# Heads taken in pairs on the two row halves of TensorE, and their value products in one piece, in the third phase of a four-phase transformer kernel

**Profile.** How to read it: one execution, slowest core, us unless ns; L and a number is a source line. 1 busy time by engine, 2 the same in 40 slices (tenths; PEclk the granted TensorE clock), 3 DMA queues, 4 the chain that set the end, 5 groups by cost and what they waited for, 6 DMA issues and landing times. The chain is left out here.

```text
span 2553.8 us, 43849 instructions
## 1 busy us (share of the span) xinstructions
PE 2215.7 (87%) x13121; PEld 1126.4 (44%) x13121; DVE 1927.2 (75%) x3685; ACT 1455.3 (57%) x3027; POOL 1359.5 (53%) x1250
## 2 busy tenths in 40 slices
PE   5778787689999999999999999947999999999848
PEld 2444444234444444444444444423555555555334
DVE  4888788487887787787877877757888888878373
ACT  3444443266676666666666666612666666666521
POOL 6899997365555566655556665122444444444320
PEclk8898899599999999999999999968999999999969
DMA  3000000000000000000000000002111111111062
GB/s 78 1 0 0 0 0 1 14 1 1 0 0 0 0 0 0 0 0 0 0 0 0 0 0 1 1 16 61 56 49 49 55 43 58 40 58 41 4 247 83
DMA packets 69160, 61.11 MB, mean 24 GB/s; under 512 B 10305, under 2 KB 60609, under 8 KB 69089
## 3 DMA queue, kind: packets, MB, share of 16 engines
q1 hardware_dynamic: 67936, 59.43, 7.5%
q10 hardware_dynamic: 1152, 0.79, 0.2%
HBM read 42.62 MB, written 17.56 MB: 24 GB/s over the span
## 5 line engine op out<-in xcount | busy, mean ns | idle before, releaser
L678 POOL TENSOR_TENSOR b_vprod<-b_xvg,b_wv 128x2560 f32<-128x2560 f32 x62 | 277.8, 4481 | 453.5 <-DVE b_wv L933 451.0
L725 ACT ACTIVATE b_probT<-banks 128x512 f32<-128x512 f32 x512 | 306.1, 598 | 324.0 <-PE banks L814 323.6
L1571 DVE TENSOR_REDUCE c_nmax<-banks 128x1 f32<-128x512 f32 (+3 forms) x1024 | 426.4, 479 | 75.1 <-PE banks L1459 72.9
L904 DVE TENSOR_REDUCE b_nmax<-banks 128x2 f32<-128x1024 f32 x256 | 312.2, 1220 | 192.1 <-PE banks L804 186.9
L714 ACT ACTIVATE b_prob<-banks,b_nmax 128x512 f32<-128x512 f32 x512 | 352.6, 689 | 18.6 <-DVE b_nmax L904 17.6
L814 PEld LDWEIGHTS banks<-ident,b_prob 128*128 128x128 f32 x2048 | 229.5, 141 | 263.2 <-issue 187.6
L814 PE MATMUL banks<-ident,b_prob 128*128 128x128 f32 x2048 | 313.4, 280 | 7.1 <-ACT b_prob L714 2.6
L1330 POOL TENSOR_SCALAR_AFFINE_SELECT c_ex<-c_ex 128x384 f32<-128x384 f32 x256 | 133.6, 522 | 331.9 <-ACT c_ex L1379 331.1
L825 PE MATMUL banks<-b_probT,b_v 128*64 128x512 f32 x1024 | 277.3, 620 | 30.6 <-issue 21.8
L804 PE MATMUL banks<-b_k,b_q 64*128 64x512 f32 x1024 | 292.2, 648 | 3.5 <-ACT b_prob L714 2.8
L1377 ACT ACTIVATE c_ex<-banks 128x512 f32<-128x512 f32 x256 | 152.9, 597 | 180.7 <-PE banks L1480 177.3
(11 more groups left out here) (233 smaller groups left out, 4046.9 us busy)
## 6 DMA issues: line engine op xcount, KB each, us to landing
d_w<-in_L_ffn_w SPq DMA_DIRECT2D x16, 1024.0 KB, 14.4
c_stack<-c_parts SPq DMA_DIRECT2D x192, 64.0 KB, 1.9
c_k<-c_stack SPq DMA_DIRECT2D x64, 96.0 KB
c_qx<-c_stack SPq DMA_DIRECT2D x128, 48.0 KB
c_k<-c_stack SPq DMA_DIRECT2D x128, 48.0 KB
x<-in_L_attn_x SPq DMA_DIRECT2D x16, 256.0 KB, 2.8
out<-x SPq DMA_DIRECT2D x16, 256.0 KB, 3.2
c_qx<-c_shifts SPq DMA_DIRECT2D x128, 6.0 KB
```

The source lines that it names most:

```text
L678: own.only(nc.gpsimd.tensor_tensor(vprod[:, :, :, :], xvg[:, i, 0:VC].rearrange("p (a e k) -> p a e k", a=1, e=E).to_broadcast([P, H, E, DH]),
L725: nc.scalar.activation(probT[:, hh, i, :], PS[:, TURN + hh, :], ACT.Copy).then_inc(turned_taken, 1)
L904: nc.vector.tensor_reduce(nmax[:, pr % 2, i, :], PS[:, 2 * (i % 2):2 * (i % 2) + 2, :], AX.X, ALU.max, negate=True).then_inc(max_ready, 1)
L1571: nc.vector.tensor_reduce(nmax[:, hf, i, hh:hh + 1], PS[:, bank, c0:c0 + (i + 1) * P], AX.X, ALU.max, negate=True).then_inc(max_done, 1)
```

**Old kernel.**

| | before |
|---|---|
| time, median of 3 (lowest to highest) | 2559.74 us (2557.78 to 2561.01) |
| profiled execution: its time, its span | 2555.55 us, 2553.8 us |
| granted TensorE clock, whole span | 0.944 |
| 1700 to 2300 us of the span: TensorE busy | 557.66 us of 600, granted clock 0.96 |
| the same stretch: VectorE, ScalarE, GpSimd busy | 480.78, 357.22, 230.68 us |

**Computes.**

```python
# b, t, c = 16, 512, 128;  h = 16 heads;  hd = 8
q3 = (x @ wq).reshape(b, t, h, 3).transpose(0, 2, 1, 3)
k3 = (x @ wk).reshape(b, t, h, 3).transpose(0, 2, 1, 3)
v = (x @ wv).reshape(b, t, h, hd).transpose(0, 2, 1, 3)
q_on_dir = jnp.einsum('bhtd,hd->bht', q3, head_dirs)
k_on_dir = jnp.einsum('bhtd,hd->bht', k3, head_dirs)
dot_scores = jnp.einsum('bhtd,bhsd->bhts', q3, k3) * scale
geo_bias = q_on_dir[..., :, None] * k_on_dir[..., None, :]
scores = jnp.where(causal, dot_scores + geo_bias, -jnp.inf)
attn = jax.nn.softmax(scores, axis=-1)
out = jnp.einsum('bhts,bhsd->bhtd', attn, v)
return out.transpose(0, 2, 1, 3).reshape(b, t, c) @ wo
```

**Modification.** Two heads lie on row halves (rows 0 and 64), and a product reads 24 or 27 rows of its half; keys are held once, not twice. First scores of a pair go into two pairs of banks in turn, in three fills; the mask is added by two products per tile and head, of 64 rows each. One reduction takes the maxima of both heads. Second scores have two banks, one for each head, filled three times per pair, and five exponentials take them. The value products of four heads run in one piece behind every second pair. The four value projections share one use, and one subtraction moves from VectorE to GpSimd.

```diff
-    GR = 32
+    GR = 64
-    S1A, S1B, S1C, S2A, OUTB, MISC = 0, 1, 2, 3, 6, 7
+    S1, S2, OUTB, MISC = 0, 4, 6, 7
+    FILLS, SECONDS = 3 * PAIRS, 6 * PAIRS
 # ScalarE
+            def exps(b, p):
+                if p % 2 == 0 and not (isinstance(b, int) and b == 0 and p < PAIRS // 2):
+                    act.wait_ge(in_out, b * GROUPS + p // 2 - 1)
+                e = 2 * p % HALF
+                n = b * SECONDS + 6 * p
+                for i in range(4):
+                    lo = BANK * (i // 2)
+                    act.wait_ge(in_second, n + i + 1)
+                    nc.scalar.activation(ex[:, e + i % 2, lo:lo + BANK], PS[:, S2 + i % 2, :],
+                                         ACT.Exp).then_inc(exp_done, 1)
+                act.wait_ge(in_second, n + 6)
+                nc.scalar.activation(ex[:, e:e + 2, 2 * BANK:EX], PS[:, S2:S2 + 2, 0:EX - 2 * BANK],
+                                     ACT.Exp).then_inc(exp_done, 2)
 # TensorE
+            def fill(b, p, i, par):
...
+                if not (isinstance(b, int) and b == 0 and p == 0 and i < 2):
+                    pe.wait_ge(max_done, n - 1)
+                buf = S1 + 2 * ((3 * p + i) % 2)
+                tiles = (((3, 0),), ((2, 0),), ((1, 0), (0, 3 * P)))[i]
+                for at, (t, c0) in enumerate(tiles):
+                    for e in range(2):
+                        rows = slice(e * GR, e * GR + ROWS)
+                        nc.tensor.matmul(PS[:, buf + e, c0:c0 + (t + 1) * P], q[rows, par, p, t * P:(t + 1) * P],
+                                         k[rows, par, p, 0:(t + 1) * P], start=(at == 0), stop=False,
+                                         skip_group_check=True)
+                for t, c0 in tiles:
+                    for a in range(2):
+                        for e in range(2):
+                            rows = slice(e * GR, (e + 1) * GR)
+                            last = nc.tensor.matmul(PS[:, buf + e, c0 + t * P:c0 + (t + 1) * P], pick[rows, a, :],
+                                                    mask_ts[rows, a, :], start=False, stop=(a == 1),
+                                                    skip_group_check=True)
+                last.then_inc(in_first, 1)
+            def second(b, p, i, par):
...
+                    pe.wait_ge(exp_done, n - 1)
+                e = i % 2
+                rows = slice(e * GR, e * GR + SHIFTED)
+                for at, (j, c0) in enumerate((((0, 0),), ((1, 0), (3, 3 * P)), ((2, 0),))[i // 2]):
+                    last = nc.tensor.matmul(PS[:, S2 + e, c0:c0 + S - j * P], k[rows, par, p, j * P:(j + 1) * P],
+                                            q[rows, par, p, j * P:S], start=(at == 0), stop=True,
+                                            skip_group_check=True)
+                last.then_inc(in_second, 1)
+                for p in range(PAIRS):
...
+                        fill(n + 1, p, 2, nxt)
+                        second(n, p, 0, par)
+                        second(n, p, 1, par)
+                    ahead(p, 0)          # fill 0 of the next pair
+                        second(n, p, 2, par)
+                        second(n, p, 3, par)
+                    ahead(p, 1)          # fill 1 of the next pair
+                        second(n, p, 4, par)
+                        second(n, p, 5, par)
+                    # a use, then the 16 value products of four heads where p is even, then a use
 # VectorE
+            def largest(b, p, i):
...
+                    last = nc.vector.tensor_reduce(nmax[:, hf, t, hh:hh + 2], PS[:, buf:buf + 2, c0:c0 + (t + 1) * P],
+                                                   AX.X, ALU.max, negate=True)
```

More of the change, by code:

```diff
@@ L1110, in phase_geometric_attention, with put @@
     ROWS = len(TERMS) * D
-    GR = 32
-    NG = P // GR
+    SHIFTED = ROWS + 3
+    GR = 64
     HALF = H // 2
-    SL = NG
-    VW = 32
+    PAIRS = H // 2
+    SETS = H // 2
+    NG, VW = 4, 32
+    GROUPS = H // NG
     EX = T * (T + 1) // 2 * P
     NEG = -1e30
-    S1A, S1B, S1C, S2A, OUTB, MISC = 0, 1, 2, 3, 6, 7
+    S1, S2, OUTB, MISC = 0, 4, 6, 7
+    FILLS, SECONDS = 3 * PAIRS, 6 * PAIRS
     BF16 = mybir.dt.bfloat16
     def plan(n):
[L1124 to L1128, removed]
+        us = [[] for _ in range(2 * PAIRS)]
+        def put(p, late, name):
+            us[2 * p + late].append(name)
         if 0 <= n < B:
-            put(c1=0, back0=10, back1=14)
+            put(0, 1, "c1")
+            put(4, 0, "back0")
+            put(6, 0, "back1")
         if 1 <= n <= B:
-            put(back2=1, back3=5, turn=6, out=7)
+            put(0, 0, "back2")
+            put(2, 0, "back3")
+            put(3, 1, "turn")
+            put(5, 1, "out")
         if n + 1 < B:
-            put(c0=9)
+            put(4, 1, "c0")
         if n + 2 < B:
-            put(xnT=2, proj=3, v0=11, v1=12, v2=13, v3=15)
+            put(1, 1, "xnT")
+            put(2, 1, "proj")
+            put(3, 0, "v")
         return us
-    START = ["xnT", "proj", "v0", "v1", "v2", "v3"]
+    START = ["xnT", "proj", "v"]
     def n_uses(n):
-        return sum(len(u) for u in plan(n).values())
-    def place_of(k, name):
-        return [u for us in plan(k).values() for u in us].index(name)
+        return sum(len(u) for u in plan(n))
     def misc_base(n, k):
@@ L1152, in misc_base, with use_at, use_of @@
         return (n - 1) * n_uses(1) + misc_base(1, 1)
+    def use_at(n, k, p, late):
+        us = plan(k)
+        if not us[2 * p + late]:
+            return None, 0
+        return us[2 * p + late][0], misc_base(n, k) + sum(len(u) for u in us[:2 * p + late])
+    def use_of(n, k, name):
+        order = [u for us in plan(k) for u in us]
+        return misc_base(n, k) + order.index(name)
     with ExitStack() as ctx:
@@ L1235, in write_stack @@
                 sp.wait_ge(stack_written, b * (2 * len(TERMS) * 16) + 2 * len(TERMS) * 16).then_inc(stack_passed, 1)
[L1237 to L1243, removed]
             def load_qk(b, par, hf):
                 if not (isinstance(b, int) and b < 2):
-                    sp.wait_ge(in_second, (b - 2) * (2 * H) + (hf + 1) * H)
-                s0, s1 = hf * SL // 2, (hf + 1) * SL // 2
-                for g in range(NG):
+                    sp.wait_ge(in_second, (b - 2) * SECONDS + (hf + 1) * (SECONDS // 2))
+                s0, s1 = hf * SETS // 2, (hf + 1) * SETS // 2
+                for g in range(2):
                     rows = slice(g * GR, g * GR + ROWS)
[L1252 to L1255, removed]
+                    for a, dst in enumerate((q, k)):
+                        sp.dma_start(dst[rows, par, s0:s1, :],
+                                     stack[b, a, 2 * s0 + g:2 * s1:2].rearrange("s r n -> r s n")
+                                     ).then_inc(qk_loaded[hf], 16)
             def move_c(b, par, hf):
@@ L1274, in _, with step @@
             write_stack(0)
-            sp.wait_ge(consts_ready, 5)
-            sp.wait_ge(keys_filled, 2)
-            load_k1(0, 0)
+            sp.wait_ge(keys_filled, 1)
             load_qk(0, 0, 0)
             load_qk(0, 0, 1)
[L1280 to L1285, removed]
-                    write_stack(n + 2)
[L1287 to L1292, removed]
+            def step(n, kind):
+                if 0 <= kind < B:
+                    move_c(n, kind % 2, 1)
+                if kind + 2 < B:
+                    write_stack(n + 2)
+                    load_qk(n + 2, kind % 2, 0)
+                if kind + 1 < B:
+                    move_c(n + 1, (kind + 1) % 2, 0)
+                if kind + 2 < B:
+                    load_qk(n + 2, kind % 2, 1)
             steps_of(step, sp.Fori)
@@ L1323, in place_v @@
                 nc.gpsimd.tensor_copy(v[:, par, :, :, 0:HD], v_next[:, :, :, :]).then_inc(v_ready, 1)
[L1325 to L1333, removed]
@@ L1335, in second_part, with causal @@
-            def second_part(b, hf, n, k):
-                pool.wait_ge(misc_taken, misc_base(n, k) + place_of(k, "c%d" % hf) + 1).then_inc(pool_passed, 1)
+            def causal(b, p):
+                pool.wait_ge(exp_done, b * SECONDS + 6 * p + 6).then_inc(pool_passed, 1)
+                for e in range(2):
+                    blocks = ex[:, (2 * p + e) % HALF, :].rearrange("p (a n) -> p a n", n=P)
+                    first_three, last = blocks[:, 0:2 * T + 1:T, :], blocks[:, 2 * T - 1, :]
+                    nc.gpsimd.affine_select(out=first_three, in_=first_three, compare_op=ALU.is_ge, fill=0.0,
+                                            base=0, pattern=[[0, T - 1], [1, P]], channel_multiplier=-1)
+                    ins = nc.gpsimd.affine_select(out=last, in_=last, compare_op=ALU.is_ge, fill=0.0,
+                                                  base=0, pattern=[[1, P]], channel_multiplier=-1)
+                ins.then_inc(masked, 1)
@@ L1345, in _ @@
             ln(0)
-            nc.gpsimd.memset(k1[:, :, :, :], 0.0).then_inc(keys_filled, 1)
```

(263 more changed lines are left out.)

152 lines of the change are left out of this document (43 added, 109 removed).

**Predicted.** TensorE bounds the third phase before; after, the two-bank hand-over sets 32 us a step, plus 13 us: 45 against 40.7. Over 16 steps about 65 us more, less a few for the shorter start: 2615 us, between 2510 and 2680.

**After the run.**

| | before | after |
|---|---|---|
| time, median (lowest to highest) | 2558.76 us (2555.05 to 2561.01) | 2793.47 us (2786.54 to 2796.59) |
| granted TensorE clock, whole span | 0.944 | 0.871 |
| first to last weight load of the first scores | 651.6 us | 863.2 us |
| the same for one of 16 steps | 40.7 us | 53.9 us |

What follows compares the result with a forecast made beforehand.

Steps and rivals of the forecast that it cites:

- the price of every stage: Third phase: a pair's loop of 4.0 us, 32 us a step, plus 13 us for value products and uses.
- their overlapped columns: Score products on TensorE: if two heads on row halves overlap, a pair costs about 1.07 us less, 8.5 us a step.
- The step of 45 us: One of 16 steps in the third phase: forecast at 45 us after the change, against 40.7 before.
- 16 steps at 4.3 us more: Third phase: the longer steps were summed to about 65 us more over 16 steps; the shorter start gives a few back.
- the next pair's first scores wait for the last exponential: Between pairs: 0.42 us from product to exponential and a release, about 0.55 us of waiting.
- The stall before the last exponential: Within a pair: ScalarE stands about 0.45 us while both banks' third fill waits for the fourth exponential.
- the piece of value products: Between two pairs, four times a step: about 2.4 us for 1280 columns, about 0.45 us a pair hidden.
- the hand-over through two score banks: Second scores to exponentials: expected to set the end, with waits of about 0.45 and 0.55 us, a pair's loop 4.0 us.
- The side on which it could have been faster: Third phase: uses and value products hide better, loop follows VectorE's 31 us; step about 37 us, kernel 2500 us; faster 0.30.

**Why the prediction had the direction right and the size wrong.**

The change made the kernel slower, 2793 us against 2559; I had forecast 2615, and no more than 2680.

The step that failed is the price of every stage: I summed durations at the full clock, and put a fall of TensorE's clock, and the change of tile size between scores and mask, at nothing. The main cause of the measured size is that clock. From 1800 to 2300 us the granted clock of the changed kernel is 0.77, where it was 1.00 before, and the other engines wait for TensorE at their hand-overs. What moved the clock in the runs is above all how few rows the score products use: 24 or 27 on each half, where every product ran over all 128 rows before, most of them zero. With 33 rows on each half the clock was 0.82 and the kernel took 2743 us; with 64 rows, and the same instructions in the same order at the same spacing, the clock was 0.93 and it took 2672 us. So at least 71 of the 235 us are the clock's, and a share of the 51 us between 24 and 33 rows that I can't part from the next point. Why so few rows lower the granted clock, no run shows. The Trainium skill, in "TensorE: Matmul & The Clock Gate", section "The HAM clock gate", gives two states of this clock, at half and at full rate. The trace agrees: it has 0.50 in windows of the changed kernel and 1.00 in the kernel before. In the changed kernel it stood at 0.50 even in 8 us in which TensorE was busy all of the time.

The second gap was the change of tile size between scores and mask. I took the products of a pair to cost only their overlapped columns, 1.07 us less. They do overlap (two of 512 columns in 0.23 us), but the fill of the two small tiles, its masks and the next second scores take 0.83 us with 24 rows and 0.62 us with 33 or 64 rows, all at the full clock. "TensorEngine Tiling (Array Packing)" of the Trainium skill says in "Key Properties" that changing the tiling mode drains TensorE; these times agree. By an estimate from these two times, 0.2 us in each of the three fills of a pair would take back 0.6 of the 1.07 us. Over the 128 pairs that is some 77 us, more than the 51 us named above, so this point may be all of them or a part.

The step of 45 us that I forecast is near what the kernel does with 64 rows, 46.6 us, at a clock that is still not full; its 2672 us lie inside my range. It was still 116 us slower than the kernel before, so the direction did not hang on the rows. My sum had two slips beside: 16 steps at 4.3 us more are 69 us and not 65, and it had no term for the last step, without first scores, which grew by 24 us in the changed kernel. It also let the next pair's first scores wait for the last exponential: in the code these wait for VectorE's maxima, and it is the second scores that wait for the exponentials. The stall before the last exponential was put at 0.45 us and measured 0.43 at the full clock; the piece of value products at 2.4 us and measured 2.36 at the full clock, but 4.17 at half. Its cost was real: spreading it again gave 50 us back at the high clock and 69 at the low one (where the clock rose from 0.77 to 0.82 as well), and put alone into the kernel before it cost 36 us; VectorE there runs dry behind it, for 1.9 us at one place.

I expected the hand-over through two score banks to set the end. That was too simple. With 64 rows and spread value products the kernel still took 66 us more than before; splitting the joint last exponential gave 16 back. The cause of the remaining 50 us stays open: the timeline has value rows and fills ahead of the second scores in TensorE's one queue while ScalarE waits, but no run took them away.

The side on which it could have been faster, a loop that follows VectorE's 31 us, did not come: VectorE was busy for 276 of 500 us, against 409 before.

**What to carry to other kernels.**

Packing small products on parts of the array saves columns, but here products on few rows went with long stretches at half the clock, and everything else that TensorE does paid for it: one piece of value products took 4.17 us there and 2.36 at the full clock. So look at the granted clock after such a change. Padding the products with zero rows took no time of its own and gave 122 us back here, of which 71 are the clock's for sure and up to 51 the change of tile size. Before halving the work of the engine that bounds a stage, ask what stands behind it: even with 64 rows and the value products spread, the kernel was 66 us slower than before, and ScalarE and VectorE stood waiting for TensorE's single queue. Long pieces in that queue are worth cutting into the places where it waits anyway.

**What the runs showed of the hardware that was not expected.**

The granted clock went with the rows of the score products: 0.77 with 24 and 27 rows on a half, 0.82 with 33, 0.93 with 64. The added rows held zeros in the queries, and still the clock rose. TensorE's busy times were 454, 432 and 419 us of 500, so the kernel in which it stood idle most had the highest clock of the three; a part of this order follows from the clock itself, since work at half the clock takes longer. Between 33 and 64 rows nothing but the row count differs; between 24 and 33 the change of tile size goes as well.
